# Feed-forward weights loaded in the preparation stage, and its token tiles passed through four buffers in unrolled code

## The edit

The feed-forward weights `wg`, `wu` and `wd` get their memory before the preparation, and their nine loads are issued in its SyncE program, behind the loads of the input and the constants. The loops over batches of the preparation pass are written out over 16 tiles; `xn`, `ps_t` and `ps_s` have four buffers each (the decay sums use some of the same PSUM banks later), VectorE normalises up to three tiles ahead of the copies, the copy to `xt` is gone, and the small product reads its operand from `xnT`. TensorE waits for the constants and the small weights alone, no longer for the two decay rows.

```diff
@@ prepare_block, sync
-            sp.dma_start(cst[:, :], keep["cst_dram"]).then_inc(w_loaded, 16)
-            sp.dma_start(ws[:, :, :], small_w).then_inc(w_loaded, 16)
+            sp.dma_start(cst[:, :], keep["cst_dram"]).then_inc(c_loaded, 16)
+            sp.dma_start(ws[:, :, :], small_w).then_inc(c_loaded, 16)
             sp.dma_start(dtb[:, :], decay_rows[0:1, :].partition_broadcast(P)).then_inc(w_loaded, 16)
             sp.dma_start(a_exp[:, :], decay_rows[1:2, :].partition_broadcast(P)).then_inc(w_loaded, 16)
+            for k, (j0, j1) in enumerate(GROUPS):
+                part = slice(j0 * P, j1 * P)
+                sp.dma_start(ffn["wg"][:, :, part], ffn["wg_dram"][:, :, part]).then_inc(ffn["w_in"][k], 16)
+                sp.dma_start(ffn["wu"][:, :, part], ffn["wu_dram"][:, :, part]).then_inc(ffn["w_in"][k], 16)
+            sp.dma_start(ffn["wd"][:, :, :], ffn["wd_dram"]).then_inc(ffn["wd_in"], 16)
 
             sp.wait_ge(comb_out, 2)
@@ prepare_block, vector (the loop over batches and its two helpers are replaced by)
+            def normalise(t):
+                if t >= DEEP:
+                    dve.wait_ge(xnt_ps, t - DEEP + 1)
+                nc.vector.tensor_scalar(xn[:, t % DEEP, :], xs[:, t, :], mean[:, t:t + 1], rstd[:, t:t + 1],
+                                        ALU.subtract, ALU.mult).then_inc(xn_ready, 1)
+            def take_small(t):
+                b, c, k = t // NC_, t % NC_, t % DEEP
+                dve.wait_ge(small_ps, t + 1)
...
+            for t in range(TILES + DEEP - 1):
+                if t < TILES:
+                    normalise(t)
+                if t >= DEEP - 1:
+                    take_small(t - DEEP + 1)
@@ prepare_block, scalar
-            with act.Fori(0, BATCH) as b:
-                for c in range(NC_):
...
-                    nc.scalar.activation(xt[:, k, :], ps_t[k][:, 0:D], ACT.Copy).then_inc(xt_ready, 1)
-                    nc.scalar.activation(xnT[:, :, bass.ds((b * NC_ + c) * P, P)],
-                                         ps_t[k][:, 0:D].rearrange("p (k t) -> p k t", k=KT), ACT.Copy).then_inc(xt_kept, 1)
+            for t in range(TILES):
+                act.wait_ge(xnt_ps, t + 1)
+                nc.scalar.activation(xnT[:, :, t * P:(t + 1) * P],
+                                     ps_t[t % DEEP][:, 0:D].rearrange("p (k t) -> p k t", k=KT), ACT.Copy).then_inc(xt_kept, 1)
@@ prepare_block, tensor (replaces the loop over batches)
-            pe.wait_ge(w_loaded, 64)
+            pe.wait_ge(c_loaded, 32)
+            def transpose_tile(t):
+                pe.wait_ge(xn_ready, t + 1)
+                if t >= DEEP:
+                    pe.wait_ge(xt_kept, t - DEEP + 1)
...
+            def project_small(t):
+                pe.wait_ge(xt_kept, t + 1)
+                if t >= DEEP:
+                    pe.wait_ge(small_out, TILES + 3 * (t - DEEP + 1))
+                for m in range(KT):
+                    last = nc.tensor.matmul(ps_s[t % DEEP][:, 0:NSMALL], xnT[:, m, t * P:(t + 1) * P], ws[:, m, :],
+                                            start=(m == 0), stop=(m == KT - 1))
+                last.then_inc(small_ps, 1)
+            for t in range(TILES + 1):
+                if t < TILES:
+                    transpose_tile(t)
+                if t:
+                    project_small(t - 1)
@@ ffn_block, sync (removed)
-        @block.sync
-        def _(sp):
-            for k, (j0, j1) in enumerate(GROUPS):
-                cols = slice(j0 * P, j1 * P)
-                sp.dma_start(wg[:, :, cols], wg_dram[:, :, cols]).then_inc(w_in[k], 16)
-                sp.dma_start(wu[:, :, cols], wu_dram[:, :, cols]).then_inc(w_in[k], 16)
-            sp.dma_start(wd[:, :, :], wd_dram).then_inc(wd_in, 16)
```

More of the change, by code:

```diff
@@ L50 @@
 KINDS = 7
+DEEP = 4
 def constants():
@@ L74, with prepare_block @@
 NCONST = IOTA + E
-def prepare_block(nc, x, small_w, decay_rows, keep, g_rows, comb_rows):
+GROUPS = ((0, 1), (1, 4), (4, 9), (9, FT))
+def prepare_block(nc, x, small_w, decay_rows, keep, ffn, g_rows, comb_rows):
     cst, xnT, prep = keep["cst"], keep["xnT"], keep["prep"]
@@ L93, in prepare_block @@
         expo = sb("expo", [P, TILES])
-        xn = sb("xn", [P, 2, D])
-        xt = sb("xt", [P, 2, D])
+        xn = sb("xn", [P, DEEP, D])
         a_b = sb("a_b", [P, UNITS])
@@ L119, in prepare_block @@
         combT = sb("combT", [P, 2, P])
[L120 to L124, removed]
+        ps_t = [ctx.enter_context(nc.psum_tensor(f"ps_t{k}", [P, 512], F32)) for k in range(DEEP)]
+        ps_s = [ctx.enter_context(nc.psum_tensor(f"ps_s{k}", [P, 512], F32)) for k in range(DEEP)]
+        ps_g = ps_t[2:] + ps_s[2:]
+        loaded, c_loaded, w_loaded = sem("x_loaded"), sem("c_loaded"), sem("w_loaded")
         vec, act_s, pow_done = sem("vec_chain"), sem("act_chain"), sem("pow_done")
         var_ready, stored = sem("var_ready"), sem("rows_stored")
-        xn_ready, xnt_ps, xt_ready, xt_kept = sem("xn_ready"), sem("xnT_ps"), sem("xt_ready"), sem("xnT_kept")
+        xn_ready, xnt_ps, xt_kept = sem("xn_ready"), sem("xnT_ps"), sem("xnT_kept")
         small_ps, small_out = sem("small_ps"), sem("small_out")
@@ L181, in _ @@
             a_av = a_a[:, :].rearrange("p (h b v c) -> p h b v c", h=NK, b=BATCH, v=REP)
[L182 to L202, removed]
-                for c in range(NC_):
-                    if c < NC_ - 1:
-                        normalise(c + 1)
-                    take_small(c)
@@ new lines, in normalise @@
+            def normalise(t):
[6 more added lines that the diff above has]
+                dve.wait_ge(small_ps, t + 1)
+                nc.vector.tensor_copy(a_bv[:, :, b:b + 1, :, c],
+                                      ps_s[k][:, 0:NV].rearrange("p (h o v) -> p h o v", v=REP, o=1)).then_inc(small_out, 1)
+                nc.vector.tensor_copy(a_av[:, :, b:b + 1, :, c],
+                                      ps_s[k][:, NV:2 * NV].rearrange("p (h o v) -> p h o v", v=REP, o=1)).then_inc(small_out, 1)
+                nc.vector.tensor_copy(routed[:, t:t + 1, :], ps_s[k][:, 2 * NV:NSMALL]).then_inc(small_out, 1)
@@ L207, in _ @@
+            for t in range(TILES + DEEP - 1):
[3 more added lines that the diff above has]
+                    take_small(t - DEEP + 1)
             dve.wait_ge(small_out, 4 * TILES)
-            dve.wait_ge(w_loaded, 64)
+            dve.wait_ge(w_loaded, 32)
+            dve.wait_ge(c_loaded, 32)
             nc.vector.tensor_tensor(a_a[:, :], a_a[:, :], dtb[:, :], ALU.add).then_inc(u_ready, 1)
@@ L267, in _ @@
         def _(act):
-            act.sem_inc(xt_kept, BASE)
-            with act.Fori(0, BATCH) as b:
[L270 to L274, removed]
-                    nc.scalar.activation(xt[:, k, :], ps_t[k][:, 0:D], ACT.Copy).then_inc(xt_ready, 1)
-                    nc.scalar.activation(xnT[:, :, bass.ds((b * NC_ + c) * P, P)],
-                                         ps_t[k][:, 0:D].rearrange("p (k t) -> p k t", k=KT), ACT.Copy).then_inc(xt_kept, 1)
+            for t in range(TILES):
+                act.wait_ge(xnt_ps, t + 1)
+                nc.scalar.activation(xnT[:, :, t * P:(t + 1) * P],
+                                     ps_t[t % DEEP][:, 0:D].rearrange("p (k t) -> p k t", k=KT), ACT.Copy).then_inc(xt_kept, 1)
             act.wait_ge(small_out, 4 * TILES)
-            act.wait_ge(w_loaded, 64)
+            act.wait_ge(w_loaded, 32)
             def units(ap):
@@ L314, in _ @@
             ident = cst[:, IDENT:IDENT + P]
-            pe.sem_inc(xnt_ps, BASE)
-            pe.sem_inc(small_ps, BASE)
-            pe.wait_ge(w_loaded, 64)
[L318 to L342, removed]
+            pe.wait_ge(c_loaded, 32)
[4 more added lines that the diff above has]
+                for m in range(KT):
+                    last = nc.tensor.transpose(ps_t[t % DEEP][:, m * P:(m + 1) * P], xn[:, t % DEEP, m * P:(m + 1) * P], ident)
+                last.then_inc(xnt_ps, 1)
+            def project_small(t):
+                pe.wait_ge(xt_kept, t + 1)
+                if t >= DEEP:
+                    pe.wait_ge(small_out, TILES + 3 * (t - DEEP + 1))
+                for m in range(KT):
+                    last = nc.tensor.matmul(ps_s[t % DEEP][:, 0:NSMALL], xnT[:, m, t * P:(t + 1) * P], ws[:, m, :],
[6 more added lines that the diff above has]
+                    project_small(t - 1)
             pe.wait_ge(g_ready, 1)
@@ L357, in _, with ffn_block @@
             nc.tensor.transpose(ps_s[1][0:rest, 0:P], flat[:, P:P + rest], ident).then_inc(comb_ps, 1)
-def ffn_block(nc, wg_dram, wu_dram, wd_dram, keep, comb_rows):
+def ffn_block(nc, keep, ffn, comb_rows):
     xnT, gate = keep["xnT"], keep["gate"]
+    wg, wu, wd, w_in, wd_in = (ffn[k] for k in ("wg", "wu", "wd", "w_in", "wd_in"))
     spans = []
@@ L370, in ffn_block @@
             at = end
-    GROUPS = ((0, 1), (1, 4), (4, 9), (9, FT))
     comb_v = comb_rows.rearrange("(t e) c -> t e c", e=E + 1)
@@ L379, in sem @@
```

(18 more changed lines are left out.)

## The program it belongs to

```python
def reference(...):                               # x is [4, 512, 256], float32
    xn = _layernorm(x, axis=-1)
    s = _L0_attn_ref(xn, ...)                     # gated delta rule, 32 value heads of 128
    g = _silu(_L0_ffn_ref(xn, ...))
    return x + s * g

# _L0_attn_ref: the two small projections that the preparation computes
    beta = jax.nn.sigmoid(hidden_states @ W_b)
    a = hidden_states @ W_a
    g = -jnp.exp(A_log) * jax.nn.softplus(a + dt_bias)

# _L0_ffn_ref: 8 experts of 176, two chosen per token, and a shared one of 704
    probs = jax.nn.softmax(x @ W_router.T)
    rw, sel = jax.lax.top_k(probs, TOP_K)
    combine = jnp.zeros((T, E), x.dtype).at[jnp.arange(T)[:, None], sel].add(rw)
    sh = _silu_and_mul(x @ Ws_gate_up, I_SH) @ Ws_down
    shared_out = sh * jax.nn.sigmoid(x @ W_sgate.T)
    h = _silu_and_mul(jnp.einsum('th,ehi->eti', x, We_gate_up), I_MOE)
    eo = jnp.einsum('eti,eih->eth', h, We_down)
    sparse_out = jnp.einsum('eth,te->th', eo, combine)
    return shared_out + sparse_out
```

## Baseline

| what | us |
|---|---|
| time, median of 3 executions | 2868.14 (2868.12 to 2871.74) |
| the profiled execution, its own time | 2867.33 |
| its span in the profile | 2865.6 |
| PE busy over the span | 2636.6 (92%) |
| DVE busy | 2002.9 (70%) |
| ACT busy | 1621.1 (57%) |
| statistics begin | 9.66 |
| first tile normalised | 22.50 |
| last small product copied out, next step begins | 67.74 |
| feed-forward stage, first load issued | 102.06 |
| its first VectorE product | 144.53 |

### One profiled run, no edit

How to read it: one execution, slowest core, us unless ns; L and a number is a source line. 1 busy time by engine, 2 the same in 40 slices (tenths; PEclk the granted TensorE clock), 3 DMA queues, 4 the chain that set the end, 5 groups by cost and what they waited for, 6 DMA issues and landing times.

```text
span 2865.6 us, 88023 instructions
## 1 busy us (share of the span) xinstructions
PE 2636.6 (92%) x34330; PEld 1955.6 (68%) x34330; DVE 2002.9 (70%) x4880; ACT 1621.1 (57%) x5068; POOL 1074.0 (37%) x1391
## 2 busy tenths in 40 slices
PE   3299999799999999999999999999999999999995
PEld 2155665577777777777777777777777777777774
DVE  3233222788888888778877888788878887788773
ACT  2111111566666666666666666666666666666662
POOL 0210220444444444444444444444444444444440
PEclk9799999899999999999999999999999999999997
DMA  1511220211121211111111111111111111111111
GB/s 43 164 39 24 62 62 1 73 42 57 42 57 42 57 49 49 49 49 49 49 49 49 49 49 49 49 49 49 49 49 49 49 49 49 49 49 49 49 49 62
DMA packets 225647, 146.87 MB, mean 51 GB/s; under 512 B 187457, under 2 KB 195937, under 8 KB 225121
## 3 DMA queue, kind: packets, MB, share of 16 engines
q1 hardware_dynamic: 219104, 123.58, 15.0%
q0 software_dynamic: 6144, 17.83, 2.6%
HBM read 115.81 MB, written 2.70 MB: 41 GB/s over the span
## 4 chain that ended last, share of the span: by engine, by line
PE 63%; DVE 9%; ACT 3%; issue 2%; DMA 2%; SPq 1%; POOL 1%; DVEq 0%; POOLq 0%; ACTq 0%
PE rps L811 11%; PE rps L736 8%; PE rps L744 7%; DVE conv L1264 6%; PE rps L698 4%; PE rps L828 4%; PE rps L715 3%; PE rps L867 3%; PE rps L858 3%; PE rps L682 3%; PE rps L841 3%; PE rps L776 2%; PE rps L785 2%; PE rps L708 2%; PE rps L685 2%
## 5 line engine op out<-in xcount | busy, mean ns | idle before, releaser
L1264 DVE SCALAR_TENSOR_TENSOR conv<-rps,w_in,conv 128x509 f32<-128x509 f32 (+2 forms) x768 | 571.9, 745 | 65.7 <-ACT conv L1052 47.6
L811 PE MATMUL rps<-xnT,w_in 128*128 128x512 f32 x1024 | 505.1, 616 | 13.5 <-DVE cols L1246 13.5
L1463 POOL TENSOR_TENSOR decay_b<-decay,beta_k 128x512 f32<-128x512 f32 x128 | 130.4, 1040 | 486.5 <-DVE beta_k L1280 486.5
L744 PE MATMUL rps<-w_z,xnT 128*128 128x256 f32 x1040 | 275.2, 388 | 0.9 <-ACT z L1001 0.7
L811 PEld LDWEIGHTS rps<-xnT,w_in 128*128 128x128 f32 x1024 | 174.7, 190 | 147.3 <-issue 123.9
L1414 POOL TENSOR_TENSOR o_t<-o_sq,q_mean 128x8 f32<-128x8 f32 x65 | 13.2, 204 | 688.6 <-ACT gated L985 688.6
L1052 ACT ACTIVATE conv<-rps,w_in 128x512 f32<-128x512 f32 x256 | 175.9, 687 | 163.2 <-PE rps L811 160.3
L736 PE MATMUL rps<-w_outn,gatedT 128*128 128x256 f32 x1056 | 241.4, 381 | 1.1 <-ACT gatedT L995 0.7
L441 DVE TENSOR_TENSOR silu_g<-fps_u,silu_g 128x512 f32<-128x512 f32 x68 | 47.0, 691 | 277.5 <-PE fps_u L460 127.7
L736 PEld LDWEIGHTS rps<-w_outn,gatedT 128*128 128x128 f32 x1056 | 201.7, 191 | 49.7 <-issue 23.8
L1066 ACT ACTIVATE qkT<-conv 128x512 f32<-128x512 f32 x128 | 80.6, 629 | 220.7 <-DVE conv L1264 220.7
(11 more groups left out here) (216 smaller groups left out, 6483.0 us busy)
## 6 DMA issues: line engine op xcount, KB each, us to landing
sums_row<-g_rows SPq DMA_DIRECT2D x65, 1024.0 KB, 5.0
scale<-comb_rows POOLq DMA_DIRECT2D x40, 256.0 KB, 5.4
w_in<-in_w_in SPq DMA_DIRECT2D x17, 520.0 KB, 3.5
bq<-bmat SPq DMA_DIRECT2D x256, 32.0 KB, 2.0
inv<-xq SPq DMA_DIRECT2D x256, 32.0 KB, 1.9
w_z<-in_w_z SPq DMA_DIRECT2D x17, 256.0 KB, 2.6
w_out<-in_w_out SPq DMA_DIRECT2D x17, 256.0 KB, 5.0
invT<-xqT SPq DMA_DIRECT2D x128, 32.0 KB, 2.1
```

What stands on the lines that cost most here:

```text
L744: last = nc.tensor.matmul(ps[Z_BANK[c // 2]][:, (c % 2) * D:(c % 2 + 1) * D], xnT[:, m, tb * T + c * C:tb * T + (c + 1) * C], w_z[:, m, :] ...
L811: last = nc.tensor.matmul(ps[PROJ_BANK[j]][:, :], w_in[:, m * 4 * P + j * P:m * 4 * P + (j + 1) * P], xnT[:, m, b * T:(b + 1) * T], start= ...
L1264: nc.vector.scalar_tensor_tensor(conv[:, j, shift:T], ps[PROJ_BANK[j]][:, 0:T - shift], w_in[:, k:k + 1], conv[:, j, shift:T], ALU.mult, A ...
L1463: nc.gpsimd.tensor_tensor(decay_b[:, us, :], decay[:, us, :], beta_k2[:, us].unsqueeze(2).to_broadcast([P, NC_, C]), ALU.mult).then_inc(db ...
```

## A guess before measuring

Two serial stretches ahead of the recurrent stage, preparation and feed-forward start, were taken to add directly to the time: 2868.1 - 19 - 20.5 = 2828.6 us, taken as 2829 us, range 2821 to 2838 us.

## Timing with the edit

The kernel now needs 1.7% less time.

The kernel after took 2818.12 us (median of 4, 2817.52 to 2819.7) against 2868.13 us before (2867.15 to 2871.74): ratio 0.9828, 95% interval 0.9814 to 0.9842.

| | before | after |
|---|---|---|
| span, us | 2865.6 | 2815.0 |
| statistics begin | 9.66 | 9.55 |
| preparation pass, first tile normalised to next step | 22.50 to 67.74: 45.24 | 22.02 to 37.87: 15.85 |
| first issue of scale to first feed-forward product | 103.00 to 144.53: 41.53 | 72.93 to 97.07: 24.14 |
| recurrent stage (from VectorE's last small memset, of cols, to the end) | 512.30 to 2865.6: 2353.3 | 464.51 to 2815.0: 2350.5 |

A forecast was written before the change was run, and what follows sets the result against it.

The forecast's parts named there:

- two serial stretches ahead of the recurrent stage: Preparation and feed-forward start: whatever the change takes off them comes off the end, 19 and 20.5 us.
- The preparation pass: Ahead of the recurrent stage: no engine bounds it before; with four buffers TensorE should, next step near 48.6 us, 19 us saved.
- the wait for scale: Feed-forward start: without weights on the DMA engines, VectorE's first product starts at 124.0 us instead of 144.53, 20.5 us saved.
- the cost of a tile on TensorE: In preparation: 0.48 us of transposes and 0.97 us of small product per tile, 22.2 us remaining from 25.65 us on.
- the last copies: End of preparation: about 0.7 us, an estimate, after TensorE's remaining work and before the next step.
- The weights behind the input: In preparation: weights travel between 5 and about 30 us in the input's queue; up to 2 us allowed for delays.
- The strongest way to the other side: Preparation and feed-forward start: weights delay input or first instructions 24 us, scale still 25 us late; 2873 us, slower 0.02.
- The dropped copy: In preparation: ScalarE's removed copy is off the path that sets the time; no saving was counted for it.

## Review

### Why the prediction was wrong: right stretches, one saving sized too small

**The measured outcome.** 2829 us were forecast, 2821 to 2838 us as the range, and 2818.12 us were measured: 50.0 us less than before, where 39.5 us less were forecast. Nearly all of it comes from two serial stretches ahead of the recurrent stage. The preparation pass went from 45.24 to 15.85 us, and the wait for scale at the start of the feed-forward stage from 41.53 to 24.14 us. With only the new pass the kernel took 2837.6 us (ratio 0.9883), with only the weight loads moved 2853.7 us (0.9937); 1.2% and 0.6% add up, within the noise, to the 1.7% of both. The larger part, nearly two thirds, is the pass, and in it the depth of the buffers: written out but with two buffers it took 35.3 us, with four 15.9 us. With two, VectorE normalises a tile only when it has copied out the product of the tile two before, so the engines wait for each other in turn; with four, TensorE is busy without a pause, and in the middle of the pass its clock rises. Against the forecast of 39.5 us, the pass gave 10.7 us more, the wait for scale 3.1 us less, and the recurrent stage, which the change doesn't touch, 2.8 us: 49.9 of the 50.0 us.

**The step that failed: the cost of a tile on TensorE.** The forecast said rightly that with four buffers TensorE would be the limit, but took its cost per tile, 0.48 us of transposes and 0.97 us of product, from a TensorE that waited for the others most of the time. That gave 19 us saved; 29.9 us were measured. The 10.7 us between forecast and measured start of the next step (48.6 and 37.87 us) are these:

- 5.0 us: the clock. The first products of the pass come every 1.19 us, those from about 30.4 us on every 0.68 us; the same four instructions take 0.96 us and then 0.56 to 0.67 us. At the lower clock throughout, the products would have spanned 18.7 us (1.35 from the first to the second, 13 x 1.19, and 1.88 for the last two, which follow each other directly and took that in the kernel before); they spanned 13.7 us (23.72 to 37.43). Of TensorE's two clock levels, 1.2 and 2.4 GHz, the durations show the lower one throughout the pass of before, where TensorE sat idle between tiles, and the change to the higher one in the middle of the pass after. It isn't the weights in flight: without them the cycle fell in the same way, near 31 us. It is TensorE's own activity: kept busy from 10.6 to 21.6 us with products of constants, it ran the pass at 0.68 us a tile from the second product on, and the pass took 12.6 us. With two buffers, where it pauses in each cycle, it stayed at the slow durations all through.
- 3.5 us: overlap. Even at the lower clock a tile costs 1.19 us in a full TensorE, not 0.48 + 0.97 = 1.45 us. From start to start the transposes take 0.43 us (24.64 to 25.07) and the product 0.76 us (25.07 to 25.83): the last 0.2 us of its 0.96 us run beside the next transposes.
- 1.9 us: the first product starts at 23.72, not at the 25.65 us that the forecast took over from before. ScalarE's table load of 1.28 us stood in the loop, ahead of the first copy of each batch, and now stands at 0.87 us; and the first tile is normalised 0.5 us earlier.
- 0.3 us: the last copies took 0.44 us, not 0.7.

The Trainium skill, "TensorE: Matmul & The Clock Gate", "What's actually happening", says that TensorE's default is the throttled state and its activity lifts the throttle. The run with the added products agrees. A TensorE that is busy beforehand is here worth 2.3 to 3.2 us of the pass (12.61 us against 14.86 and 15.85 us in two profiles without the added products).

**The wait for scale: right cause, saving overstated by 3.1 us.** The forecast said that the weights on the same DMA engines delayed scale, and that without them its last load would land 4.8 us after its issue, as in the second of the four batches: 20.5 us saved. The cause holds, since moving the weight loads alone brought the wait from 41.5 to 24.5 us. But 17.4 us were saved, as VectorE could start only 7.9 us after the end of the last issue. The 4.8 us were a median, and the wait ends with the slowest load: in the kernel after the 24 loads took 4.6 us in the median and 8.4 us at most (counted from the start of a load's issue, which itself takes some 0.7 us). The second batch was also a favourable one. GpSimd's timeline of the kernel before:

```profile
201.30 13.04 POOL L411 DMA_DIRECT2D scale<-comb_rows  x20 [82.07 <-DVE hid L444]
219.38 2.98 POOL L411 DMA_DIRECT2D scale<-comb_rows  x4 [5.04 <-issue]
290.83 15.98 POOL L411 DMA_DIRECT2D scale<-comb_rows  x24 [68.48 <-DVE hid L444]
```

In the second batch GpSimd paused for 5.04 us after 20 of the 24 issues, so the transfers could catch up, and the slowest load took 6.3 us. In the third batch it issued all 24 without a pause, as in the first, and with no weights beside them. The view of the tile scale in the kernel before, 285 to 312 us, shows what that gives:

```profile
DMA to landing us min/median/max: 3.4/4.3/8.9
```

So the profile of before held the figure that the first batch needed: 8.9 us, not 4.8. In the first batch of the kernel after, 4.46 MB keep the DMA engines busy for 19.7 us, longer than the 16.24 us of issuing, and the transfer sets the end. What makes GpSimd pause, no run here shows. The Trainium skill, "DMA: Bandwidth & Descriptors", "Queues, rings and completion order", says that a DMA engine takes turns between the queues it has work for, a packet at a time. The trace fits this, though it doesn't show the order of the packets: beside the weights the median landing of a 256 KB load of scale was 19.3 us, without them 5.3 us.

**The weights behind the input: right.** Up to 2 us were allowed for what they delay; the statistics began at 9.55 us, against 9.66 before, and with only the loads moved the pass kept its length to 0.01 us. The strongest way to the other side, a delay of 24 us, had nothing in it.

**The dropped copy: right.** It was called off the path; with it put back the pass took 15.11 us, no longer than without.

**The recurrent stage: no term of the forecast, 2.8 us of the result.** It took 2353.3 us in the profile of before and 2350.5 us after, but 2356.7 us when the kernel after was run again (2821.9 us in all, against 2872.8 us for the kernel before beside it). At the same point of the same code the lead over the kernel before wanders between 43.6 and 52.0 us within the one pair of profiles, up and down; why, no run shows. The change doesn't touch this stage, and 2.8 us are well within the 2350.5 to 2363.8 us that it took in eight profiles, so this part is taken as chance, of which the forecast range took no account. Without it the time would still have been near 2821 us, at the range's edge, so the range was missed in part by chance; that the time came near its edge at all is the cost of a tile on TensorE.

### What to carry to other kernels

- When a change turns TensorE from waiting to full, don't cost its work by durations read where it waits. Take the start-to-start distance of the same kind of work in a stretch where it is full, and work out a second sum with durations at the higher clock; the difference was 5.0 us here, 18.7 against 13.7.
- A wait for many loads ends with the slowest, so take the longest time from issue to landing, not the median, and from a batch in which the queue was as full. Compare the busy time of the transfers with the time of issuing, and look whether the issuing engine paused.
- In a pass that goes round three engines, count what the last engine must finish before the first may begin again: two buffers tied normalising to the copies of the tile two before, four untied them, and the cycle fell from 2.23 to 1.19 us before the clock added its share.

### What the runs showed of the hardware

In these traces the granted clock isn't to be trusted ahead of its first recorded change. In the kernel before it reads 1.00 from the start to 90 us, in which these two products of the decay sums fall (first fence, timeline; second, windows: busy us of PE, PEld, DVE, ACT, POOL, then the granted clock):

```profile
86.22 2.07 PE L346 MATMUL ps_g<-g_hi,cst 128*128 128x512 f32 x2 [19.13 <-DVE g_lo L231]
```

```profile
86.00:90.00 4.00, 3.78 (x5) 1.71 (x6) 3.59 (x14) 0.00 (x0) 0.00 (x0) 1.00 0.00 0
```

In the kernel after, the same products have the same length, and the column reads 0.50:

```profile
56.42 2.08 PE L343 MATMUL ps_t<-g_hi,cst 128*128 128x512 f32 x2 [18.99 <-DVE g_lo L238]
```

```profile
22.00:30.00 8.00, 7.37 (x36) 7.00 (x36) 4.49 (x24) 2.30 (x6) 0.00 (x0) 1.00 0.73 306
30.00:38.00 8.00, 7.36 (x63) 6.70 (x61) 6.42 (x42) 5.11 (x11) 0.00 (x0) 1.00 0.01 3
38.00:56.00 18.00, 0.00 (x0) 0.00 (x0) 15.17 (x22) 3.91 (x8) 0.00 (x0) 0.57 0.00 0
56.00:60.00 4.00, 3.58 (x4) 1.51 (x5) 3.62 (x13) 0.00 (x0) 0.00 (x0) 0.50 0.00 0
```

TensorE is as busy from 22 to 30 as from 30 to 38 us, at 1.00 in both, and yet does 36 instructions in the one and 63 in the other. The column records the fall after 38 us, but not the rise near 30. The length of a known instruction tells the clock where the column can't. A reader of the profile before who goes by that column can't foresee the 5.0 us. The Trainium skill warns of this in "TensorE: Matmul & The Clock Gate", "Seeing it yourself": the recorded clock events have been seen to be unreliable on trn2.

The moment at which TensorE turns fast differs between profiles of the same pass: its instructions take their fast durations from near 30.4, 30.9 and 28.2 us on (the kernel after, the new pass alone, the kernel after once more), 5.5 to 8.2 us after the first transpose, and the length of the pass varies with it: 15.85, 15.97 and 14.86 us.
